# Two-layer transformer kernel: seven PSUM banks shared by a plan, exponentials one head at a time, light pairs in the third block

## The diff under test

The order of stage 3's pairs goes from "block 1, block 2, block 3 mixed with pairs of block 0" to "block 1, block 2 with four pairs of block 0 mixed in, block 3, the last four pairs of block 0". Scores, maxima and transposes take banks 1 to 7 (the two pairs seen as four single banks) by a plan that a small model of the engines' times draws up once, in Python. The exponential of a step is two instructions, one for each head of the pair, with a semaphore of its own. In the first stages, the low half of the down projection's weight is taken on GpSimd instead of VectorE, its factor 0.5 moves into the last addition and into the gate, some steps change places, and the down product of layer 1 waits for the last tile only before the passes that use it. A third buffer holds the context of a block.

```diff
             ("w", 2), ("wh", 3), ("w", 3), ("proj", 1), ("proj", 2), ("ffn", 0, 0), ("ffn", 0, 1), ("proj", 3), ("wh", 4),
-            ("ffn", 0, 2), ("wh", 5), ("w", 5), ("w", 4), ("ffn", 0, 3), ("xb", 0), ("ffn", 0, 4), ("ls", 1), ("ffn", 0, 5),
+            ("ffn", 0, 2), ("wp", 4), ("wh", 5), ("w", 5), ("ffn", 0, 3), ("xb", 0), ("ffn", 0, 4), ("ls", 1), ("ffn", 0, 5),
             ("ffn", 0, 6), ("ln", 1), ("xb", 1), ("ffn", 0, 7)]
...
         plan += [("ffn", b, i), ("proj", n + i + 1)]
     plan += [("ffn", b, 3), ("ffn", b, 4), ("kv", b), ("kvx",), ("qT", 0, 0), ("qT", 0, 1), ("ffn", b, 5), ("comb", b)]
-    plan += [("out", 0, 0), ("out", 0, 1), ("ffn", b, 6), ("ffn", b, 7), ("oT", 0, 0), ("oT", 0, 1), ("ffn", b, MS)]
-    plan += [("down", n), ("wo", 0, 0), ("wo", 0, 1), ("ls2", 0), ("w2", 0), ("w2", 1), ("ln2", 0), ("down", n + 1)]
-    plan += [("w2", 2), ("w2", 3), ("down", n + 2), ("xT", 0, 0), ("xT", 0, 1), ("w2p", 5), ("w2", 4), ("down", n + 3)]
+    plan += [("out", 0, 0), ("out", 0, 1), ("ffn", b, 6), ("ffn", b, 7), ("ffn", b, MS), ("oT", 0, 0), ("oT", 0, 1)]
+    plan += [("down", n), ("wo", 0, 0), ("wo", 0, 1), ("ls2", 0), ("w2", 0), ("w2", 1), ("w2s",), ("ln2", 0)]
+    plan += [("down", n + 1), ("w2p", 5), ("w2", 2), ("w2", 3), ("down", n + 2), ("w2", 4), ("xT", 0, 0), ("xT", 0, 1)]
+    plan += [("down", n + 3)]
     plan += [("into2",)]
     return plan
...
         plan += gated(b, 1) + [("c", b)] + nxt["out"] + nxt["out'"]
-        plan += gated(b, 2) + [("k", b, 0), ("vs", b), ("v", b, 0)] + gated(b, 3) + nxt["oT"] + nxt["oT'"] + gated(b, 4)
-        plan += [("k", b, 1), ("st", b, 1)] + gated(b, 5) + nxt["wo"] + nxt["wo'"] + [("v", b, 1)] + nxt["ln"]
+        plan += gated(b, 2) + [("k", b, 0), ("vs", b)] + gated(b, 3) + nxt["oT"] + nxt["oT'"]
         if b == NB - 2:
             plan += [("ld", *s) for s in STEPS[:EARLY]]
+        plan += gated(b, 4) + [("k", b, 1), ("st", b, 1)] + gated(b, 5) + nxt["wo"] + nxt["wo'"]
+        plan += [("v", b, 0)] + nxt["ln"] + [("v", b, 1)]
         if b < NB - 1:
             plan += [("d1", b, 0)] + nxt["xT"] + nxt["xT'"] + [("d1", b, 1)]
     return plan
@@ -186,11 +189,12 @@
 }
-HEADS_FIRST = [[(1, p)] for p in range(PAIRS)] + [[(2, p)] for p in range(PAIRS)]
-GROUPS = HEADS_FIRST + [[(3, p), (0, p)] for p in range(5)] + [[(3, 5)], [(3, 6)], [(3, 7), (0, 5), (0, 6), (0, 7)]]
+GROUPS = [[(1, p)] for p in range(PAIRS)] + [[(2, p), (0, p)] for p in range(4)] + [[(2, p)] for p in range(4, PAIRS)]
+GROUPS += [[(3, p)] for p in range(PAIRS - 1)] + [[(3, PAIRS - 1)] + [(0, p) for p in range(4, PAIRS)]]
 STEPS = [s for group in GROUPS for s in group]
 TURN = {s: n for n, s in enumerate(STEPS)}
 FINISH = [s[0] for s in STEPS if s[1] == PAIRS - 1]
+CONTEXT = {1: 0, 2: 1, 3: 0, 0: 2}
...
+def share_banks(steps):
+
+    te = ve = se = 0
+    free, shared = dict.fromkeys(range(1, 8), 0), {}
+    for s in steps:
+        kind = s[0]
+        if kind in ("pv", "dn"):
+            te += 1100 if kind == "dn" else 480 if s[3] % 2 else 700
+            if kind == "dn":
+                ve = max(ve, te + 200) + 400
+                free[shared["dm", *s[1:]][0]] = ve + 200
+            continue
+        if kind not in ("sx", "sxd", "mx", "mt", "ct", "fa", "fb", "dm"):
+            continue
+        shared[s] = tuple(sorted(free, key=lambda i: free[i])[:2 if kind in ("sx", "sxd") else 1])
+        te = max(te, *(free[i] for i in shared[s]))
+        if kind in ("sx", "sxd"):
+            columns = BLK - max(0, s[3] - TPB * s[1]) * P
+            te += columns // 2 + 20
+            for i in shared[s]:
+                se = max(se, te + 200) + columns * 4 // 5 + 80
+                free[i] = se + 200
+        elif kind == "mx":
+            ve = max(ve, te + 400) + reading(s)
+            te += 220 if s[5] else 70
+            free[shared[s][0]] = ve + 200
+        elif kind == "dm":
+            te += 1100
+            free[shared[s][0]] = 1 << 30
+        elif kind == "fb":
+            te += 800
+            ve = max(ve, te + 200) + 400
+            free[shared[s][0]] = ve + 200
+        else:
+            te += 300
+            se = max(se, te + 250) + 300
+            free[shared[s][0]] = se + 200
+    return shared
+
+
 def whole_plan():
...
     "dn": [("down2_done", 1), ("ffn_added", 1)],
-    "sx": [("s_done0", 1), ("s_done1", 1), ("p_exp", 1)],
-    "sxd": [("s_done0", 1), ("s_done1", 1), ("p_exp", 1), ("p_masked", 1)],
+    "sx": [("s_done0", 1), ("s_done1", 1), ("p_exp0", 1), ("p_exp1", 1)],
+    "sxd": [("s_done0", 1), ("s_done1", 1), ("p_exp0", 1), ("p_exp1", 1), ("p_masked", 1)],
     "pv": [("pv_done", 1)],
...
                      "mx": "mx_red", "mt": "m_neg", "ct": "cx_norm", "fa": "fin_lo", "fb": "fin_sum",
-                     "dm": "ffn_added"}
-
-
+                     "dm": "ffn_added", "f1": "h2_raw", "sx": "p_exp{}", "sxd": "p_exp{}"}
+
+
+        views = [bank[i][:] for i in range(4)] + [gu[i][:, e, :] for i in range(2) for e in range(2)]
+        shared = share_banks(plan[plan.index(("f1", NB - 1, M1 - 1)):])
         banks_of, before_in_bank = {}, {}
         holder, rounds = {}, {2: 0, 3: 0}
         for s in plan:
-            if s[0] in ("T", "qT", "oT", "xT") and s[2] == 0 or s[0] == "down" and s[1] % TPB == 0 or s[0] == "v" and s[2] == 1:
+            if s[0] in ("T", "qT", "oT", "xT") and s[2] == 0 or s[0] == "down" and s[1] % TPB == 0 or s[0] == "v" and s[2] == 0 and s[1] < NB - 1:
                 banks_of[s] = (1,)
             elif s[0] == "proj":
                 banks_of[s] = (2, 3) if s[1] != 1 else ()
             elif s[0] in ("T", "qT", "oT", "xT", "down", "out", "wo", "v", "d1"):
                 banks_of[s] = (2 + rounds[2] % 2,)
                 rounds[2] += 1
+            elif s in shared:
+                banks_of[s] = shared[s]
+            elif s[0] == "f1" and s[1] == NB - 1:
+                banks_of[s] = (4, 5) if (s[1] * M1 + s[2]) % 2 == 0 else (6, 7)
             elif s[0] in bank_free:
                 banks_of[s] = (1 + rounds[3] % 3,)
                 rounds[3] += 1
             else:
                 continue
-            before_in_bank[s] = [holder[i] for i in banks_of[s] if i in holder]
-            holder.update({i: s for i in banks_of[s]})
-
-        def bank_of(step):
-            return bank[banks_of[step][0]]
-
-        def wait_bank(pe, step):
-
-            for user in before_in_bank[step]:
-                wait(pe, bank_free[user[0]], ("dn", *user[1:]) if user[0] == "dm" else user)
+            before_in_bank[s] = [holder.get(i) for i in banks_of[s]]
+            holder.update({i: (s, e) for e, i in enumerate(banks_of[s])})
+
+        def bank_of(step, e=0):
+            return views[banks_of[step][e]]
+
+        def wait_bank(pe, step, which=slice(None)):
+
+            for user, e in filter(None, before_in_bank[step][which]):
+                wait(pe, bank_free[user[0]].format(e), ("dn", *user[1:]) if user[0] == "dm" else user)
         block = ctx.enter_context(nc.Block())
...
                     if kind == "d1":
-                        wait(pe, "h2_lo", ("f1", b, M1 - 1))
                         wait(pe, "w2_lo", ("w2", 6))
                     for t in range(2):
                         i = 2 * pair + t
...
-                                         lambda a, m: wd1[:, a, m, :], M1)
+                            if i == 0:
+                                wait(pe, "h2_lo", ("f1", b, M1 - 2))
+                            product(pe, o[:, tiles(t, D)], lambda a, m: hT2[:, a, m, tiles(i)],
+                                    lambda a, m: wd1[:, a, m, :], M1 - 1, stop=False)
+                            if i == 0:
+                                wait(pe, "h2_lo", ("f1", b, M1 - 1))
+                            mm = product(pe, o[:, tiles(t, D)], lambda a, m: hT2[:, a, M1 - 1, tiles(i)],
+                                         lambda a, m: wd1[:, a, M1 - 1, :], 1, start=False)
                     mm.then_inc(S["nat_done"], 1)
                 elif kind in ("q", "c", "k"):
...
                         wait_row(pe, TURN[j, p])
-                    if scores >= 2:
-                        pe.wait_ge(S["p_exp"], scores - 1)
-                    else:
-
-                        wait(pe, "h2_raw", last("f1"))
                     for e in range(2):
+                        wait_bank(pe, step, slice(e, e + 1))
                         rows = slice(64 * e, 64 * (e + 1))
-                        pe.matmul(gu[scores % 2][:, e, off:], k_stack(j, p)[rows, tiles(kt)], qs[slot][rows, off:],
+                        pe.matmul(bank_of(step, e)[:, off:], k_stack(j, p)[rows, tiles(kt)], qs[slot][rows, off:],
                                   start=True, stop=True).then_inc(S[f"s_done{e}"], 1)
-                    scores += 1
                 elif kind == "pv":
                     _, j, p, kt = step
                     own = ("sxd" if kt >= TPB * j else "sx", j, p, kt)
@@ -889,8 +937,9 @@
```

(65 more changed lines are left out.)

## What the kernel has to compute

```python
xn = layernorm(x)
q = elu(xn @ Wqk + bqk); k = q; v = silu(xn @ Wv + bv); u = silu(xn @ Wu + bu)      # heads of 16
out = q @ (k.T @ v) per head
x = x + (u * layernorm(out, g, b)) @ Wo + bo + mlp(xn, 1024) + mlp_routed(xn, 128) * comb_w
xn = layernorm(x)
q = xn @ W_q.T; c = xn @ W_dkv.T; k = c @ W_uk.T; v = c @ W_uv.T                    # 16 heads of 16
attn = softmax(where(causal, q @ k.T, -inf) / 4)
x = x + (attn @ v) @ W_o_w.T + W_o_b + ternary_mlp(xn, 704)
```

## Where the time went without the edit

| What | Before |
|---|---|
| median of three runs | 879.72 us (879.6 to 882.19) |
| profiled execution: its time, its span | 879.75 us, 878.0 us |
| TensorE busy | 803.0 us (91%) |
| VectorE busy | 661.8 us (75%) |
| ScalarE busy | 423.9 us (48%) |
| GpSimd busy | 230.5 us (26%) |
| granted TensorE clock, mean | 0.984 of full speed |

### Profiler output for the unedited kernel

The page is one execution under the profiler, slowest core; times in us unless marked ns, Lnnn a source line. Parts: engine busy times, 40 slices in busy tenths (PEclk is TensorE's granted clock), DMA queues, the critical chain, the costliest instruction groups (busy, mean ns, idle before and its releaser), DMA issues. The chain is left out here.

```text
span 878.0 us, 15993 instructions
## 1 busy us (share of the span) xinstructions
PE 803.0 (91%) x5944; PEld 546.9 (62%) x5944; DVE 661.8 (75%) x1577; ACT 423.9 (48%) x624; POOL 230.5 (26%) x283
## 2 busy tenths in 40 slices
PE   4779999997887989979899999999999999999997
PEld 3669898886866978766645545444545445445545
DVE  4766866768677475657679998999998888899823
ACT  4421423322332332313166656677666666667783
POOL 1753745544234242422111110010110111100111
PEclk9889999999999999999999999999999999999999
DMA  9500000003030212173323442241320333232001
GB/s 323 210 0 1 0 2 0 1 1 114 1 116 22 70 61 72 70 190 110 108 73 85 97 96 59 63 97 38 79 61 25 91 85 78 63 66 59 16 2 49
DMA packets 27869, 60.55 MB, mean 69 GB/s; under 512 B 3216, under 2 KB 11920, under 8 KB 26704
## 3 DMA queue, kind: packets, MB, share of 16 engines
q1 hardware_dynamic: 27792, 59.54, 24.2%
HBM read 44.71 MB, written 18.74 MB: 72 GB/s over the span
## 5 line engine op out<-in xcount | busy, mean ns | idle before, releaser
L1318 DVE TENSOR_REDUCE mxp<-bank 128x1 f32<-128x512 f32 x384 | 242.5, 684 | 24.2 <-PE bank L861 23.2
L1051 ACT ACTIVATE pr<-pairA 128x1024 f32<-128x1024 f32 (+1 forms) x160 | 150.3, 940 | 122.8 <-PE pairA L882 100.8
L904 PE MATMUL bank<-pr,vv 128*32 128x256 f32 (+1 forms) x2304 | 164.1, 373 | 0.6 <-ACT cxT L1061 0.5
L1468 POOL TENSOR_SCALAR_AFFINE_SELECT pr<-pr 128x256 f32<-128x256 f32 x128 | 50.7, 408 | 391.3 <-ACT pr L1051 391.3
L1051 ACT ACTIVATE pr<-pairB 128x1024 f32<-128x1024 f32 (+2 forms) x160 | 135.7, 848 | 3.1 <-PE pairB L882 3.1
L1324 DVE CUSTOM_DVE_ANT_0 junk<-bank,cmask 128x128 bf16<-128x128 f32 (+3 forms) x256 | 117.8, 487 | 22.5 <-PE bank L861 20.4
L904 PEld LDWEIGHTS bank<-pr,vv 128*32 128x32 f32 x2304 | 65.8, 109 | 68.3 <-issue 38.2
L861 PE MATMUL bank<-ks,qs_early 63*128 63x512 f32 (+3 forms) x264 | 92.3, 430 | 9.1 <-DMA qs_early<-scr_q 2.4
L861 PE MATMUL bank<-ks_late,qs_late 63*128 63x512 f32 (+3 forms) x200 | 72.2, 419 | 2.5 <-DVE mxp L1318 0.7
L861 PEld LDWEIGHTS bank<-ks,qs_early 63*128 63x128 f32 x264 | 42.2, 185 | 50.9 <-DVE mxp L1318 24.1
L1424 POOL TENSOR_TENSOR hT<-hr,hT 128x512 fp32r<-128x512 f32 x36 | 46.6, 1294 | 75.5 <-ACT hT L970 75.5
(11 more groups left out here) (167 smaller groups left out, 1387.5 us busy)
## 6 DMA issues: line engine op xcount, KB each, us to landing
scr_q<-qks SPq DMA_DIRECT2D x24, 256.0 KB
scr_k<-qks SPq DMA_DIRECT2D x24, 256.0 KB
qs_early<-scr_q SPq DMA_DIRECT2D x44, 126.0 KB
ks_late<-scr_k SPq DMA_DIRECT2D x10, 512.0 KB
ks<-scr_k SPq DMA_DIRECT2D x8, 384.0 KB
ks_late<-scr_k SPq DMA_DIRECT2D x8, 384.0 KB
ks<-scr_k SPq DMA_DIRECT2D x6, 512.0 KB
qs_late<-scr_q SPq DMA_DIRECT2D x20, 126.0 KB
```

The source lines that it names most:

```text
L904: mm = pe.matmul(bank[0][32 * c:32 * c + 32, lo - hf * 2 * P:2 * P], vv[:, kt, 2 * p + e, :], pr[:, g % 4, e, lo:(hf + 1) * 2 * P], start= ...
L1051: act.activation(pr[:, g % 4, :, off:], gu[g % 2][:, :, off:], ACT.Exp, scale=QK_SCALE)\
L1318: dve.tensor_reduce(to, scores[:], AX_X, ALU.max).then_inc(S["mx_red"], 1)
L1468: pool.affine_select(out=square, in_=square, compare_op=ALU.is_ge, fill=0.0, base=0, pattern=[[0, 2], [1, P]], channel_multiplier=-1).then ...
```

## Forecast, written ahead of the run

The prediction took VectorE's row maxima to set the pace of the attention stage, with three banks coupling it too tightly to TensorE. It summed 879.7 - 13 + 2 - 2.5 = 866 us, range 848 to 884.

## Measured

Change in run time: -1.5%.

The changed kernel took 867.07 us, the median of four runs (866.29 to 867.87), beside 880.43 us for the kernel before in the same comparison. The ratio is 0.9846, with a 95% interval of 0.9825 to 0.9866. The profiled execution took 867.62 us, with a span of 865.9 us.

The account below looks back on a forecast made before the run.

Parts of the forecast that it names:

- The largest term: Attention stage: seven shared banks remove a little under half of VectorE's 30.6 us of waits, -13 us.
- VectorE paces the attention stage, and three banks couple it too tightly to TensorE: -13 us.: Attention stage, from about 435 us: VectorE sets the pace; seven shared banks let TensorE have more maxima ready, -13 us.
- The split exponential costs ScalarE 0.17 us a step, 40 us in all, of which 2 us show.: Attention stage: 2 x 0.596 - 1.025 = 0.17 us per full step, mostly in ScalarE's idle third, +2 us near the end.
- some 25 steps after 800 us: End of the attention stage: steps whose split exponentials cost 4 us, half of it showing, +2 us.
- 17% more work for ScalarE: Attention stage: ScalarE's added work from the split exponential, named in the case for slower, 40 us in all.
- Moving the light pairs forward is worth 0.: Attention stage: the new pair order leaves the sum of maxima and exponentials as it was, 0 us.
- The first two stages bring -2.5 us.: First two stages: reordering works on gaps such as TensorE's 6.2 us between 350 and 400 us, -2.5 us over both.
- The way to slower: a static plan that guesses reader times wrongly.: Attention stage: scores wait behind a bank VectorE holds, ScalarE runs dry and catches up late, 893 us; chance of slower 0.18.

## Review

### Why the prediction came out as it did

The prediction was 866 us, and the kernel took 867.07 us (before: 880.43 us in the same comparison). The main cause of the gain is the sharing of seven PSUM banks between scores, maxima and transposes: with only the banks put back as they were (scores alternate on two pairs, maxima take turns in three), the kernel took 878.12 us. So the sharing is worth about 11.1 of the 13.4 us. The largest term held in its mechanism, and near enough in size. That the total came within about a microsecond is luck: the attention stage gained more than was added up for it, and the first two stages did not gain.

The traces show this best by the time from the first exponential to the end, one trace for each kernel:

| Kernel | us |
|---|---|
| before | 443.4 |
| new first stages and new order of the pairs, old banks, one exponential | 439.1 |
| the same with two exponentials | 438.7 |
| shared banks and two exponentials, old order of the pairs | 435.3 |
| the changed kernel, but seven banks in plain rotation | 434.5 |
| the changed kernel | 428.2 |

The prediction gave this stage -13 + 2 + 0 = -11 us, and it got -15.2: 8 to 10.5 us from the banks and 4 to 7 us from the order of the pairs, depending on which is changed first. (The split goes with the banks in the one case, and the third context buffer with the order in the other.)

*VectorE paces the attention stage, and three banks couple it too tightly to TensorE: -13 us.* Right in the coupling, and close in size. Between the first exponential and the last full maximum, TensorE's weight loads waited 76 us for VectorE to read a maximum before and about 36 us after. With only the banks put back they waited 66 us again, and that stretch took 379.4 us against 369.7, with VectorE idle for 38.8 us against 32.0. The prediction got its 13 us from VectorE's waits for TensorE, a little under half of 30.6 us. Those waits were 28.6 us in the stretch before, 25.2 with only the banks put back, and 20.2 in the changed kernel, so the banks took 5 us of them; the stretch became 9.7 us shorter, as VectorE lost less time in other gaps and in broken overlap too (last section). What delays VectorE is the order of work: TensorE does its steps in order, so a maximum that finds no free bank also holds back the scores and context products behind it, and VectorE meets the delay a little later. The Trainium skill says in "PSUM — Partial Sum Buffer", Engine vs sequencer instructions, that matmuls start and complete in program order. The timeline of a kernel whose scores were tied to a pair of banks (932.6 us) agrees: a maximum for a free bank stands behind scores that wait 0.51 us, and VectorE then runs dry for 0.82 us. That VectorE alone sets the pace is not shown: TensorE reads busy for 363.6 of the 369.7 us, and no run made the work of either engine shorter.

*The split exponential costs ScalarE 0.17 us a step, 40 us in all, of which 2 us show.* This step failed in its size. ScalarE's busy time grew by 442.6 - 423.9 = 18.7 us, not 40. And none of it shows: with the banks put back, the kernel took 878.12 us with two exponentials and 879.13 us with one. The sum of two lengths was the wrong price, as two instructions that follow each other overlap. From the changed kernel's timeline of ScalarE:

```profile
626.09 0.59 ACT L1100 ACTIVATE pr<-bank 128x512 f32<-128x512 f32 x1
626.57 0.60 ACT L1100 ACTIVATE pr<-pairB 128x512 f32<-128x512 f32 x1
627.04 0.62 ACT L1100 ACTIVATE pr<-bank 128x512 f32<-128x512 f32 x1
```

Each takes 0.60 us, but the starts are 0.47 to 0.48 us apart. Two cost about 1.08 us where one over both heads took 1.025. The Trainium skill says in "ScalarE: Activation LUTs", What ACT_TABLE_LOAD costs, that back-to-back activations overlap by about 93 ns. The trace shows somewhat more, 0.11 and 0.13 us in these rows. Two smaller readings were off as well. The prediction counted some 25 steps after 800 us, where the trace before has 56 exponentials. And its 17% more work for ScalarE is the price of a single step: 40 us would be 9% of ScalarE's 423.9 us.

What the split gives is not time on ScalarE but freedom of place: one exponential over two heads wants two banks side by side. With scores tied to such pairs, while maxima still took any of the seven banks, the kernel took 932.6 us with one exponential and 928.02 us with two. Scores had to wait for both banks of a pair, either of which could hold a maximum that VectorE had not read. With two exponentials these waits of TensorE's weight loads came to 46 us from 437 to 810 us, against 3.6 us in the changed kernel. So half of the idea, with this plan, is 50 us slower than none of it; up to 9 us of that (an estimate) may be the clock, granted at 0.98 of full speed over 431 us in place of 1.00. Whether a better plan could make pairs work was not tried.

*Moving the light pairs forward is worth 0.* This step failed: with the old banks and one exponential, the new order took the attention stage from 443.4 to 439.1 us. The stretch up to the last full maximum went from 388.0 to 380.2 us, and what follows from 55.4 to 58.9. The longer end, which the prediction expected from the split, is this move. With the shared banks the order is worth 435.3 - 428.2 = 7.1 us, of which up to 3.4 us (an estimate) may be the clock, granted at 0.94 over the last 57.2 us of the old order's trace. The prediction reasoned that the sum of maxima and exponentials stays as it was, which holds, but not how the pairs fill each other's gaps: with the old banks, VectorE was idle for 43.2 us of that stretch before and 39.8 after the move. In whole-kernel times the spread of the first stages may hide this: 879.13 us with the old banks (ratio to before 0.9974, 0.9953 to 0.9995), and 872.8 us (867.47 to 874.9) with shared banks and the old order. So the order is worth 4 to 7 us by these traces, one for each kernel, and 1 to 6 us by the medians; its size stays open.

*The first two stages bring -2.5 us.* Not seen. The first exponential starts at 434.6 us in the trace before, and at 437.7 in the one after. In six other traces with the same new first stages it starts at 433.8, 434.0, 434.6, 435.6, 437.5 and 437.6 us, a run-to-run spread of 4 us around the old value. The mean granted clock over the first 250 us goes with it in part: 0.99 of full speed in a run at 434.6 us and 0.95 in those at 437.7 and 437.6, but 0.97 in runs at 434.0 and at 437.5. A loss is as possible as a gain: over whole runs the mean clock was 0.984 before (median of 19) and 0.978 with the new first stages, the new order, old banks and one exponential (median of ten), where the runs at 0.975 took 880.2 to 881.0 us and those at 0.986 to 0.988 took 875.2 to 876.2. The first stages were not undone alone, so what they are worth stays open.

*The way to slower: a static plan that guesses reader times wrongly.* It did not come. Plain rotation over the seven banks, with no model at all, took 869.93 us. The danger was there in another shape, the tie of scores to a pair.

The Trainium skill gives a reading that fits in "Perfetto Trace Analysis", Optimization Strategy: a gap that keeps coming back on the engine that should be saturated can mean too few buffers. With the old banks and all else as in the changed kernel, that gap was VectorE's 38.8 us in 379.4, and the shared banks took about a sixth of it.

### What to carry to other kernels

When several kinds of short-lived results each have their own small ring of banks, and one in-order engine fills them all, try one pool before tuning any of them: a pool of seven gave 11 us where three plus four did not. A plain rotation got 8 us of that by whole-kernel times, and 4 of 10 us within the attention stage, so the order in which banks are handed out is worth a look too. Beware of pooling by halves: a user that needs two neighbouring places waits for the slower of the two and holds up everything behind it, which here came out 50 us slower than no pool. Judge a change by the stage that it acts in: the spread of 4 us in the first stages hid what the order of the pairs gained. Price a split instruction by the distance of starts in a back-to-back stretch, not by the sum of two lengths.

### What the runs showed of the hardware

Instructions on ScalarE and VectorE overlap with the next one when it is ready: the exponentials above by 0.11 and 0.13 us, and maxima by 0.08. Full row maxima in a row on VectorE start 0.60 us apart, though each takes 0.68 us, as in this stretch of the changed kernel:

```profile
704.37 0.69 DVE L1364 TENSOR_REDUCE mxp<-pairB 128x1 f32<-128x512 f32 x1 [0.23 <-PE pairB L914]
704.97 0.68 DVE L1364 TENSOR_REDUCE mxp<-pairA 128x1 f32<-128x512 f32 x1
705.57 0.68 DVE L1364 TENSOR_REDUCE mxp<-bank 128x1 f32<-128x512 f32 x1
```

So a short starvation costs more than the idle time that the profile shows for it: the overlap of 0.08 us goes as well. VectorE's busy time fell along with its idle time, from 340.6 to 337.7 us between the first exponential and the last full maximum, when the changed kernel is compared with the one that has only the banks put back. Both have the same 899 instructions there, and their lengths add up to 395.3 and 395.7 us. What grew is the overlap, by 2.5 us: 737 instructions instead of 717 started before the one ahead had ended.

One exponential over both heads overlaps in the same way: in the stretch of the 932.6 us kernel that follows, two start 0.92 us apart.

```profile
649.67 1.02 ACT L1101 ACTIVATE pr<-pairA 128x1024 f32<-128x1024 f32 x1 [1.45 <-PE pairA L933]
...
650.59 1.02 ACT L1101 ACTIVATE pr<-pairB 128x1024 f32<-128x1024 f32 x1
```

In a full queue the split therefore costs about 2 x 0.475 - 0.92 = 0.03 us a step, an estimate from these rows and those of the split exponentials above.
